# Edge columns by DMA, first products ahead of the constants, x in three pieces, and v's 1x1 convolution as three products of halves

### What does this kernel compute?

```python
def _L0_conv_ref(x, qkv_w, qkv_dw_w, proj_w):        # x: (8, 96, 256, 256) float32
    qkv = _conv(x, qkv_w, 'VALID')                   # 1x1, 96 -> 288 channels
    qkv = _conv(qkv, qkv_dw_w, 'SAME', groups=3 * C) # depthwise 3x3
    q, k, v = jnp.split(qkv, 3, axis=1)              # 6 heads of 16 channels, tokens = pixels
    q = q / norm(q); k = k / norm(k)                 # over the 65536 pixels
    attn = softmax(einsum('bhcn,bhdn->bhcd', q, k) * scale)
    out = einsum('bhcd,bhdn->bhcn', attn, v).reshape(B, C, H, W)
    return _conv(out, proj_w, 'VALID')

x = x + _L0_conv_ref(_gn(x), ...)   # _gn: group norm, 32 groups of 3 channels
x = x + _L1_conv_ref(_gn(x), ...)   # depthwise 3x3, its taps made per image from the pooled input
```

### Which lines change?

Four things are changed:

- The edge columns come from a tensor of their own in one DMA, and no longer by ScalarE's copies out of the statistics tiles.
- The first lag products no longer wait for the constants; the copy that they read as moving side has a semaphore of its own and is made ahead of the high half; the raw ring has four slots instead of six; 6 products for each of the first four rows of tiles run ahead of the sums, their results unused.
- The first part of x for x1 is loaded in three pieces behind three waits instead of one.
- A pair's 512 pixels are copied by ScalarE to fp32r (x_high); GpSimd subtracts that from x to make x_low; the weights are split the same way once. TensorE then multiplies high by high, high by low and low by high in fp32r instead of one full-precision product.

```diff
-RAW_RING = 6
+RAW_RING = 4
+WARM = 6
+V_HIGH = 2
+FIRST_X = [0, 31, 70, C]
 def coefs_after(block):
-    return [block // COEF_STEP] if block % COEF_STEP == 0 and block // COEF_STEP < NL else []
+    return [block // COEF_STEP] if block % COEF_STEP == COEF_STEP - 1 and block // COEF_STEP < NL else []
...
@@ sync
+            sp.dma_start(edge_cols[0:C, :, 1:1 + H], x_cols).then_inc(edge_cols_loaded, 16)
...
+            def first_x(part):
+
+                a, b = FIRST_X[part], FIRST_X[part + 1]
+                sp.dma_start(x1_even[:, a:b, :, :], x_first[:, a:b, :, :]).then_inc(x_first_loaded, 16)
+
             for u in range(V_RING):
                 load_unit(u)
+            sp.wait_ge(v_made, NU * UP)
+            first_x(0)
+            sp.wait_ge(v_last_stored, LATE * 16)
+            sp.dma_start(sel[:, :], select).then_inc(select_loaded, 16)
+            sp.wait_ge(v_tap, taps_done(NU + 1))
+            first_x(1)
             sp.wait_ge(v_late_stored, 32)
-            sp.dma_start(x1_even[:, :, :, :], x_first).then_inc(x_first_loaded, 16)
+            first_x(2)
...
@@ gpsimd
+            def low_v(n):
+
+                u, p = n // UP, n % UP
+                pool.wait_ge(v_high, n + 1)
+                if n >= V_HIGH:
+                    pool.wait_ge(v_made, n - V_HIGH + 1)
+                nc.gpsimd.tensor_tensor(x_low[:, n % V_HIGH, :], xv[u % 2][:, p * 512:(p + 1) * 512],
+                                        x_high[:, n % V_HIGH, :].bitcast(f32), ALU.subtract).then_inc(v_low, 1)
...
-            for u in range(2, NU):
-                v_load(u)
-                v_store(u - 2)
+            for u in range(NU):
+                low_v(u * UP)
+                low_v(u * UP + 1)
+                if 2 <= u + 1 < NU:
+                    v_load(u + 1)
+                if u >= 2:
+                    v_store(u - 2)
+                if u >= 1:
+                    last_tap_store(u - 1)
+                low_v(u * UP + 2)
+                low_v(u * UP + 3)
...
@@ tensor
-            pe.wait_ge(ident_loaded, 16)
...
-                    pe.wait_ge(hi_written, row + HALO + 1)
+                    pe.wait_ge(xm_written, row + HALO + 1)
...
-                if p == 0:
-                    pe.wait_ge(xv_loaded[u % 2], (u // 2 + 1) * 16)
+                pe.wait_ge(v_low, n + 1)
...
-                nc.tensor.matmul(bank(V_BANK)[0:C, :], w_fold[0:C, QK:3 * C], xv[u % 2][:, p * 512:(p + 1) * 512],
-                                 start=True, stop=True).then_inc(v_made, 1)
+                high, low = x_high[:, n % V_HIGH, :], x_low[:, n % V_HIGH, :]
+                nc.tensor.matmul(bank(V_BANK)[0:C, :], w_high[:, :], high, start=True, stop=False)
+                nc.tensor.matmul(bank(V_BANK)[0:C, :], w_high[:, :], low, start=False, stop=False)
+                nc.tensor.matmul(bank(V_BANK)[0:C, :], w_low[:, :], high, start=False, stop=True).then_inc(v_made, 1)
 
             small = bank(V_BANK)
+            for row in range(HALO + 2):
+                pe.wait_ge(xm_written, row + 1)
+                for _ in range(WARM):
+                    nc.tensor.matmul(small[:, 0:LAGN], xm[:, 0, 0:128], xm[:, 0, 0:LAGN], start=True, stop=True)
...
@@ scalar
-            def high_half(row):
+            def moving_half(row):
...
-                ins = copy(xm[:, slot, :], inner)
+                copy(xm[:, slot, :], inner).then_inc(xm_written, 1)
+
+            def high_half(row):
+
                 if is_inner(row):
-                    ins = copy(xt[:, row % RING, 0:LINE], raw[:, row % RAW_RING, :])
-                ins.then_inc(hi_written, 1)
+                    copy(xt[:, row % RING, 0:LINE], raw[:, row % RAW_RING, :]).then_inc(hi_written, 1)
...
+            def high_v(n):
+
+                u, p = n // UP, n % UP
+                eng.wait_ge(xv_loaded[u % 2], (u // 2 + 1) * 16)
+                if n >= V_HIGH:
+                    eng.wait_ge(v_made, n - V_HIGH + 1)
+                copy(x_high[:, n % V_HIGH, :], xv[u % 2][:, p * 512:(p + 1) * 512]).then_inc(v_high, 1)
...
+                if n + V_HIGH < NU * UP:
+                    high_v(n + V_HIGH)
...
-                for i in stats_after(blk):
-                    eng.wait_ge(stats_loaded[i % 4], (i // 4 + 1) * 16)
-                    rows = st_x[i % 4][:, :].rearrange("c (h w) -> c w h", w=W)
-                    for j in range(2):
-                        ins = copy(edge_cols[0:C, 2 * j:2 * j + 2, 1 + i * U:1 + (i + 1) * U],
-                                   rows[:, j * (W - 2):j * (W - 2) + 2, :])
-                    ins.then_inc(edge_cols_taken, 1)
...
```

More of the change, by code:

```diff
@@ L294 @@
 DVE_STEPS = (["moments0", "mean_sq0", "sums0", "squares0", "mean0", "meansq0", "var0", "vareps0", "rstd0", "fold_diag0",
-              "fold0", "folded_qk", "ring_taps", "row_sums", "col_sums", "out_rows2", "out_rows1", "out_cols2", "out_cols1", "corner_rows2",
+              "fold0", "folded_qk", "ring_taps", "w_low", "row_sums", "col_sums", "out_rows2", "out_rows1", "out_cols2", "out_cols1", "corner_rows2",
               "corner_rows1", "corners2", "corners1", "rect_rows", "rect_cols", "rect", "rect_col0", "rect_col12",
@@ L305 @@
              + ["spread0", "spread1", "spread2"])
-ACT_STEPS = (["std0", "folded_v"] + ["acc0", "acc2", "acc4"] + [f"ring{j}" for j in range(RING_EARLY)]
+ACT_STEPS = (["std0", "folded_v", "w_high"] + ["acc0", "acc2", "acc4"] + [f"ring{j}" for j in range(RING_EARLY)]
              + ["lags1"] + ["lag_w0", "lag_w2", "lag_w4", "lag_w6"]
@@ L313, in at, with build @@
     return steps.index(name) + 1
-def build(nc, x, x_tiles, x_first, x_blocks, x_bottom, x_edge, qkv_wT, dw_t, lag_t, dw_rep, dw_v, proj_wT, w1T, bn, w2T, b2, bias,
+def build(nc, x, x_tiles, x_first, x_blocks, x_bottom, x_edge, x_cols, qkv_wT, dw_t, lag_t, dw_rep, dw_v, proj_wT, w1T, bn, w2T, b2, bias,
           const, select, out, out_edges):
@@ L405, in build @@
         raw = sb("x_turned_raw", [128, RAW_RING, LINE], stack=turned_stage)
+        x_high = sb("x_high", [C, V_HIGH, 512], f32r, turned_stage)
+        x_low = sb("x_low", [C, V_HIGH, 512], f32r, turned_stage)
+        w_high, w_low = [sb(f"w_v_{n}", [C, C], f32r, turned_stage) for n in ("high", "low")]
         v_last_tap = sb("v_last_tap", [C, U * W], stack=turned_stage)
@@ L475, in build @@
         selections_loaded, w_2T_loaded = sem("selections_loaded"), sem("w_2T_loaded")
-        hi_written, lo_written = sem("hi_written"), sem("lo_written")
+        xm_written, hi_written, lo_written = sem("xm_written"), sem("hi_written"), sem("lo_written")
         tail_written, row_summed = sem("tail_written"), sem("row_summed")
@@ L479, in build @@
         stats_taken = sem("stats_taken")
-        edge_rows_loaded, edge_cols_taken, lag_row_loaded = (sem("edge_rows_loaded"), sem("edge_cols_taken"),
+        edge_rows_loaded, edge_cols_loaded, lag_row_loaded = (sem("edge_rows_loaded"), sem("edge_cols_loaded"),
                                                              sem("lag_row_loaded"))
         xv_loaded = [sem(f"xv_loaded_{n}") for n in "ab"]
+        v_high, v_low = sem("v_high"), sem("v_low")
         v_made, v_kept, v_halo, v_begun, v_tap = (sem("v_made"), sem("v_kept"), sem("v_halo"), sem("v_begun"),
@@ L547, in row_load @@
                 if row >= RAW_RING:
-                    sp.wait_ge(hi_written, row - RAW_RING + 1)
+                    sp.wait_ge(xm_written, row - RAW_RING + 1)
                     if is_inner(row - RAW_RING):
@@ L596, in load_unit @@
                     sp.dma_start(x_in[i][:, 0:STRIPS * C], x_bottom).then_inc(x_loaded[i], 16)
+            def first_x(part):
+                a, b = FIRST_X[part], FIRST_X[part + 1]
+                sp.dma_start(x1_even[:, a:b, :, :], x_first[:, a:b, :, :]).then_inc(x_first_loaded, 16)
             for u in range(V_RING):
                 load_unit(u)
+            sp.wait_ge(v_made, NU * UP)
[4 more added lines that the diff above has]
+            first_x(1)
             sp.wait_ge(v_late_stored, 32)
-            sp.dma_start(x1_even[:, :, :, :], x_first).then_inc(x_first_loaded, 16)
+            first_x(2)
             for u in range(V_RING, NUNITS):
                 load_unit(u)
-                if u == V_RING:
-                    sp.wait_ge(v_last_stored, LATE * 16)
-                    sp.dma_start(sel[:, :], select).then_inc(select_loaded, 16)
+                if u == CU:
                     sp.wait_ge(pe_did, at(PE_STEPS, "v_x"))
@@ L632, in _ @@
                     pool.wait_ge(stats_taken, (i - 3) * UP)
-                    pool.wait_ge(edge_cols_taken, i - 3)
                 pool.dma_start(st_x[i % 4][:, :],
@@ L637, in _ @@
             stats_done(pool)
-            pool.wait_ge(edge_cols_taken, NU)
             pool.wait_ge(coef_stored, 16)
@@ L650, in v_load, with rows_of, last_tap_store @@
                                    xv_loaded[u % 2], 16)
+            def low_v(n):
[5 more added lines that the diff above has]
```

(43 more changed lines are left out.)

### What does the profiler show before the change?

The page is one execution under the profiler, slowest core; times in us unless marked ns, Lnnn a source line. Parts: engine busy times, 40 slices in busy tenths (PEclk is TensorE's granted clock), DMA queues, the critical chain, the costliest instruction groups (busy, mean ns, idle before and its releaser), DMA issues.

```text
span 1225.9 us, 16128 instructions; the slowest of 8 cores (1213.6 to 1225.9 us)
## 1 busy us (share of the span) xinstructions
PE 1178.1 (96%) x6388; PEld 984.7 (80%) x6388; DVE 973.4 (79%) x1126; ACT 600.4 (49%) x1072; POOL 134.2 (11%) x245
## 2 busy tenths in 40 slices
PE   4899899999999999999999999999989999999998
PEld 3688777777777777777777777777789999999998
DVE  1567663989899999998989898988873687776887
ACT  4243254566666565666665656563120333433455
POOL 2011102010011010101010101010200111111100
PEclk9999999999999999999999999999997899999999
DMA  9999972556475757675766666446968677887524
GB/s 254 230 239 239 264 207 66 153 129 189 127 196 132 202 130 199 133 194 122 189 143 186 139 190 132 126 102 140 259 176 229 217 244 243 254 267 242 188 113 165
DMA packets 43482, 225.17 MB, mean 184 GB/s; under 512 B 6892, under 2 KB 7765, under 8 KB 27622
## 3 DMA queue, kind: packets, MB, share of 16 engines
q0 software_dynamic: 20704, 119.95, 39.7%
q1 hardware_dynamic: 22460, 101.14, 27.7%
q10 hardware_dynamic: 244, 3.06, 0.8%
HBM read 146.71 MB, written 77.41 MB: 183 GB/s over the span
## 4 chain that ended last, share of the span: by engine, by line
PE 75%; DVE 5%; ACT 4%; DMA 2%; issue 1%; ACTq 0%; DVEq 0%
PE banks L759 38%; PE banks L1015 15%; PE banks L956 9%; PE banks L775 8%; DVE v_sum_a L1076 1%; DVE v_sum_b L1076 1%; PE banks L829 1%; ACT x_turned L1385 1%; DMA v_sum_b<-in_x 1%; DMA v_in<-v 1%; ACT v_last_tap L1448 1%; ACT x_moving L1385 1%; PE banks L877 1%; DVE x_turned L1062 1%; PE banks L848 1%
## 5 line engine op out<-in xcount | busy, mean ns | idle before, releaser
L759 PE MATMUL banks<-x_moving,x_turned 128*128 128x480 f32 x3072 | 759.1, 402 | 21.9 <-DMA constants<-in_const 17.0
L759 PEld LDWEIGHTS banks<-x_moving,x_turned 128*128 128x128 f32 x3072 | 580.9, 190 | 179.2 <-issue 65.5
L1076 DVE SCALAR_TENSOR_TENSOR v_sum_a<-v_rows_a,v_dw,v_sum_a 96x1024 f32<-96x1024 f32 (+2 forms) x168 | 272.9, 1647 | 32.9 <-ACT v_sum_a L1444 29.9
L1076 DVE SCALAR_TENSOR_TENSOR v_sum_b<-v_rows_b,v_dw,v_sum_b 96x1024 f32<-96x1024 f32 (+1 forms) x161 | 271.5, 1710 | 24.7 <-ACT v_sum_b L1444 21.9
L1572 ACT ACTIVATE y<-banks,bias_all 128x128 f32<-128x128 f32 x384 | 109.9, 370 | 165.1 <-PE banks L1015 165.1
L1314 DVE TENSOR_TENSOR bands<-constants,spread 128x264 f32<-128x264 f32 x384 | 143.0, 424 | 2.8 <-PE banks L1015 1.6
L775 PE MATMUL banks<-v_x,w_fold 96*96 96x512 f32 x256 | 131.5, 594 | 3.4 <-ACT v_rows_a L1422 2.8
L956 PE MATMUL banks<-out_w,v_in 97*128 97x128 f32 x1016 | 124.9, 283 | 3.9 <-DMA v_in<-v 3.4
L956 PEld LDWEIGHTS banks<-out_w,v_in 97*128 97x128 f32 x1016 | 121.7, 200 | 4.2 <-DMA v_in<-v 3.4
L1422 ACT ACTIVATE v_rows_b<-banks,v_bias 96x512 f32<-96x512 f32 x64 | 46.8, 731 | 134.8 <-PE banks L775 134.8
L1422 ACT ACTIVATE v_rows_a<-banks,v_bias 96x512 f32<-96x512 f32 x64 | 47.2, 737 | 126.9 <-PE banks L775 126.9
(11 more groups left out here) (230 smaller groups left out, 655.4 us busy)
## 6 DMA issues: line engine op xcount, KB each, us to landing
x_turned_raw<-in_x_tiles SPq DMA_DIRECT2D x64, 576.0 KB, 7.4
v_x<-in_x POOLq DMA_DIRECT2D x48, 768.0 KB, 11.6
v_in<-v SPq DMA_DIRECT2D x32, 768.0 KB, 5.7
v<-v_last_tap POOLq DMA_DIRECT2D x31, 768.0 KB, 10.0
x_in<-in_x_blocks SPq DMA_DIRECT2D x24, 768.0 KB, 7.1
out<-y POOLq DMA_DIRECT2D x72, 256.0 KB, 4.7
v<-v_sum_a POOLq DMA_DIRECT2D x16, 768.0 KB, 8.8
v<-v_sum_b POOLq DMA_DIRECT2D x16, 768.0 KB, 8.8
```

Of the source, the lines that this page charges most:

```text
L759: ins = nc.tensor.matmul(bank(k)[:, 0:LAGN], xt[:, slot, start:start + 128], xm[:, first:first + 5, p * C:(p + 1) * C], start=(r == 0 and ...
L1076: return nc.vector.scalar_tensor_tensor(made, rows, v_dw[:, t:t + 1], made, ALU.mult, ALU.add)
```

### How long did it take before?

| | |
|---|---|
| measured, median of 3 | 1241.54 us |
| the profiled execution's own time | 1228.41 us |
| its span on the slowest core (all cores: 1213.6 to 1225.9) | 1225.9 us |
| TensorE matmul busy | 1178.1 us (96%) |
| VectorE busy | 973.4 us (79%) |
| ScalarE busy | 600.4 us (49%) |
| GpSimd busy | 134.2 us (11%) |
| PE in the chain that ended last | 75% |

### Did it help?

Slower: a run takes 6.0% more time than it did.

The changed kernel took 1306.97 us (median of 4 runs, 1306.03 to 1311.75) beside 1244.57 us for the kernel before (median of 4). The ratio is 1.0597, 95% interval 1.055 to 1.0643: it is taken over fast runs alone, without those that the chip's slower state lengthened, and so goes with the fastest run of the kernel before, 1233.35 us, and not with the median, which would give 1.050. The profiled execution has a span of 1304.2 us. So each experiment is compared with kernels timed there.

The account below looks back on a forecast made before the run. The stage with v was to pass from TensorE-bound to VectorE-bound: 128 us of subtractions less 49 spare, 79 us longer. 1241.5 + 79 - 8 gave some 1312, stated as 1308 us, 8 in 10 between 1219 and 1345.

Parts of the forecast that it names:

- The main cause: Stage with v: GpSimd's 128 subtractions exclude VectorE's two-input instructions and add to their time; VectorE-bound, 79 us longer (28 to 133).
- The price of a subtraction: Stage with v: each GpSimd subtraction of 512 columns costs 1.0 us, midway between 0.60 and 1.42; 128 us in all.
- The spare time of VectorE: Stage with v: VectorE has 37.8 us to spare in 500, about 49 us over the stage's 650 us.
- The start: Kernel's beginning: the first lag product, at 16.97 us before, comes perhaps 3 us earlier.
- the edge columns and the pieces of x: Edge columns by DMA and x loaded in pieces: together about 5 us saved.
- The prediction's way to the other side: GpSimd's reads hardly delay VectorE; TensorE's 8 us, 3 at the start, about 9 elsewhere count: 1221 us; no separate chance.
- What the halves save on TensorE: Stage with v: three products at 0.72 us replace a 0.78 us pair; some 8 us over 128 pairs, lost behind VectorE.
- The sum: Whole kernel: 1241.5 + 79 - 8, some 1312 us; stated as 1308 because dependencies leave the bounds uneven.

### Why was the prediction right, and where its terms were off?

Three terms come back below. A pair is v's 1x1 convolution for 512 pixels, made 128 times; the taps are VectorE's part of the depthwise 3x3 that follows; the low halves are VectorE's subtractions that prepare x for the lag products, TensorE's main work. Taps and low halves both read two inputs from SBUF.

**The main cause, forecast and shown.** The prediction said that GpSimd's 128 subtractions would not run beside VectorE's two-input instructions but be added to their time, and that the stage with v would pass from TensorE's pace to VectorE's, 79 us longer. The stage became 72.1 us longer (650.9 to 723.0). VectorE's taps and low halves, the same instructions as before, took 121 us more, 0.95 us for each subtraction on GpSimd, and from 240 to 850 us VectorE was busy 605 of 610 us. With GpSimd only filling the tile of the low half with zeros, three fills of 0.52 us for each subtraction and with every wait in place, the kernel took 1276.1 us against 1312.1 for the changed kernel on the same chip, and VectorE's busy time was 973.1 us, that of the kernel before. With v's 1x1 convolution put back as one full-precision product, and all else kept, it took 1289.9 us beside 1292.6 for the kernel before. So GpSimd's reading beside VectorE is the cause, and large enough for the whole loss. The Trainium skill, page "SBUF — State Buffer", section "Who interferes with whom", says that a VectorE instruction with two SBUF inputs contends with a GpSimd instruction that reads SBUF and not with one that only writes it; these runs agree on both halves, 0.95 us per subtraction (0.22 us per copy, which reads one input) and nothing per fill.

**The price of a subtraction.** It was put at 1.0 us, midway between VectorE's own pace (0.60 us) and a GpSimd fill's rate three times over (1.42 us). As what VectorE loses, that is close: 121 of 358 taps and low halves were longer, by 1.0 us on average, which is 0.95 us for each of the 128 subtractions. As a duration of the instruction, which is how it was derived, it was too low: the shortest on the chip was 1.28 us and the median 2.0 us. That the two differ was not foreseen, so the nearness of this term is luck in part.

**The spare time of VectorE.** It was put at 49 us, and it was used up: 557 of 610 us busy before, 605 after. With the measured 121 us in place of 128, the prediction's own subtraction gives 72 us for the stage, and 72.1 were measured.

**The start.** The first lag product was expected 3 us earlier than at 16.97 us. It came 18.8 us later, at 35.76 us: the ring of raw rows has four slots, the fifth row is needed before the first product, and its load waits for a slot and then queues behind the constants and the statistics. This step failed. It cost under 1 us in the end. From its first lag product to the first product of the statistics (at 179.3 us before, 180.2 now) TensorE had 11.4 us of waits in the kernel before and 0.1 us in the changed one, and made the same 654 matmuls in 6.5 us less of busy time.

**The first pair.** Not in the prediction: 13 small loads that GpSimd issues in 6.2 us stand ahead of its first subtraction, and TensorE waited 7.0 us for it; the first pair moved from 194.2 to 202.5 us. The 5 us expected from the edge columns and the pieces of x are not to be seen as such: from the last lag product to the end it is 378.7 instead of 380.8 us. The kernel with the full-precision product put back is 3 us below the one before, with the ranges overlapping, and 6 to 10 us below it on cores with the same granted clock. The prediction's way to the other side counted about 9 us for the same parts, and no row stood behind them.

**What the halves save on TensorE.** Put at 0.06 us per pair, 8 us in all. In stretches with a granted clock of 1.00 a pair and 18 lag products repeat every 4.66 us in the changed kernel and every 4.82 before, 0.16 us per pair or 20 us in all: the term held less than half of it. It counted for nothing behind VectorE, as was said. Where VectorE has room it does count: with the subtraction on VectorE the kernel took 1273.6 and 1274.3 us, beside 1289.9 us with the full-precision pair put back and 1292.6 and 1290.6 for the kernel before.

**The sum.** 1308 us was forecast, 1307.0 measured. That this is within 1 us is partly luck. The forecast starts from 1241.5 us, which is 8 us above the fastest run of the kernel before, and adds 66.5 us (71 by the sum itself, 79 less 8). The increase that was measured is 74 us over the fastest run of the kernel before (1233.4) and 78 us between the profiled spans: the stage 72.1, the late first pair 8.3, less 2.1 at the end. The stage was put 7 us too high, and the first pair was left out.

### What carries over to other kernels?

Before work goes to an idle GpSimd, look at what VectorE does meanwhile: if VectorE is nearly full with instructions of two SBUF inputs, an instruction of GpSimd that reads two inputs is paid for in VectorE's time, and VectorE would do the same work in less of it (0.68 us here against 0.95). Count the slack of the second busiest engine before relieving the busiest one; here it was 8%, and TensorE's 20 us were bought with 121 us of VectorE's. A loss that comes from such a change shows as longer durations of instructions that the diff doesn't touch.

### What did the runs show that was not expected?

- GpSimd's copy with one input, 0.61 us at its shortest, cost VectorE 0.22 us each, a third of its length; its subtraction with two inputs, 1.28 us, cost 0.95 us, three quarters.
- The loss comes in equal pieces: with the subtractions one in three of VectorE's taps and low halves was longer, nearly all of them by 0.9 to 1.1 us, and the rest were untouched; with the copies one in four was longer, by 0.30 us on average. Each piece is about 0.3 us short of the GpSimd instruction's shortest duration.
- The ratio of two kernels depends on the clock when they are bound by different engines: 1.0597 in the first measurement, and 1.0176 in a later one, where TensorE's granted clock was about 0.9 on the slowest cores of the kernel before and not 0.99 as at first. Only that kernel slowed with it (1244.6 to 1290.6 us, against 1307.0 to 1312.1).
- Cores with granted clocks of 0.85 and 0.96 made the same number of matmuls, 2375, in the same 610 us of the VectorE-bound stage.
